# The skip term of two scans: from a scaled copy and an addition to a diagonal matmul in the PSUM sum

## The chip, the cores and the metric

The kernel runs on one core of one Trainium2 chip. The metric is the device time of one execution in microseconds (us), the lower the better. Three executions of the kernel before took 2062.34, 2069.95 and 2072.84 us, median 2069.95 us.

## The reference, cut to what matters

The program computes a small vision tower on 16 images: a tokenizer, a bidirectional state space block (Mamba, one pass forward and one over the flipped sequence) and a mixture of experts. Each layer's result is added to its input. The change touches only the state space block. Per direction, with B images, L positions, D = 64 channels and N = 16 states:

```python
xz = jnp.einsum('bld,ed->ble', x, in_w);  xc, z = jnp.split(xz, 2, axis=-1)
xprev = jnp.pad(xc, ((0, 0), (1, 0), (0, 0)))[:, :-1]
xc = jax.nn.silu(xprev * conv_w[:, 0] + xc * conv_w[:, 1] + conv_b)
dbc = jnp.einsum('bld,ed->ble', xc, xproj_w)
dt = jax.nn.softplus(jnp.einsum('blr,dr->bld', dbc[..., :R], dt_w) + dt_b)
...                                   # h = exp(dt A) h + dt B xc, y = h . C
y = ys.transpose(1, 0, 2) + Dp * xc   # the skip term
y = y * jax.nn.silu(z)
return jnp.einsum('bld,ed->ble', y, out_w)
```

The sequence is three copies of the same 784 tokens. The kernel scans only one copy (785 positions, TC) and works out what the other two copies differ in from the state that is left at the end.

## The kernel before, in words

Three stages run one after the other in one program: `tokenize`, `mamba` (from about 235 us to 1412 us of the span) and `experts`. Only `mamba` is changed.

`mamba` loops over 16 images, two per turn of a hardware loop (`par` 0 and 1). Per image there are 16 tiles, t = 0 to 15. A tile is 8 channels x 16 states on 128 partitions and 786 positions. Tiles 0 to 7 are the forward direction, 8 to 15 the backward one (NJ = 8). The order of the work is written out by hand for each engine, and the engines meet by counting semaphores: `T[...]` count tiles, `S[...]` count steps of an image.

One tile goes through the engines so:
- ACT, `decay` (L894, L897): two exponentials of the time steps `dts`, which ACT's DMA queue (L887) loads by a broadcast of 786 KB from memory into one of four buffers. The load for tile t+4 is issued at tile t.
- PE, `spread_u` (L751): a selection matmul in bf16 puts the input of tile t+2 into PSUM. It waits for the `chs` of tile t.
- DVE: `inputs` (L1047) multiplies that by B for tile t+1, the scan (L1067) runs tile t, L1077 takes the last column, and L1082 multiplies the state by C into `chs`.
- POOL (L718): `cps`, the same for the decay products, which carry the other two copies.
- PE, `sum_y` (L814) adds `chs` over the tiles of a direction into PSUM partitions 0 to 63 of two banks (512 and 273 columns), and `sum_w` (L820) adds `cps` of the tile four before (LAG) into partitions 64 to 127 of the same banks. Their matmuls alternate in the instruction stream.
- ACT evacuates: `keep_y` (L955) after tiles 7 and 15, `keep_w` (L962) after every four tiles.

Between the tiles the same engines prepare image n+1 and finish image n-1, at fixed tiles:
- PE: `conv` (L764) at t = 0, `dt_full` (L780) at 1, `gates` (L773) at 5, `b_or_c` (L791) at 6 to 9, `project` (L807) of the image's result at 12 to 14.
- ACT: `convolved` (L904, a table load and Silu, makes `xc`) at 1, softplus at 2 to 5, `gated` (L913) at 6, copies of B and C (L945) at 7 to 10, `turn_back` (L940) at 9, `skipped` (L950) at 15.
- POOL: softplus sums at 6 and 7, `prepare_u` at 8, `split` (L669) at 9 and 10, and `finish` of the image before: step 0 at t = 1, step 1 at t = 2, steps 2 and 3 at 5, step 4 at 7, step 5 at 9.
- SP: loads and stores, and after `split` the `restack` of the next image's input (12 small transfers).

The skip term before: at t = 15 ACT writes `skip` = xc scaled by D (L950, Identity with a scale per partition); at t = 1 of the next image POOL adds it to `yall` (L687, `finish` step 0), and at t = 2 multiplies the sum by the gate (L691, step 1). The first `sum_y` of a direction (t = 0 and t = 8) opens the PSUM sum with start=True. Before it PE waits for `yev` (that `keep_y` has emptied the banks' lower half), and then in `w_ready` for `cp`, the weights of `sum_w` and `wev` (that `keep_w` has emptied the upper half).

Of the kernel before, what the change touches and what calls it, by code (L numbers as in the profile page):

```python
# [8 lines left out]
ALU = mybir.AluOpType  # L9
ACT = mybir.ActivationFunctionType  # L10
# [4 lines left out]
D = 64  # L15
# [13 lines left out]
TC = NT + 1  # L29
TP = TC + 1  # L30
C0 = 512
DB = 8
NJ = D // DB
TILES = 2 * NJ
# [11 lines left out]
    ("wp1", 128, 128), ("wp1T", 128, 128), ("wp2", 128, 128), ("wp2T", 128, 128),  # L46
    ("cen", 128, 128), ("avg", 128, 128), ("ones1", KF, KF),
    ("inx", 128, 2 * D), ("convw", 128, 2 * D), ("inz", 128, 2 * D),
    ("convb", 128, 1), ("dtb", 128, 1), ("dvec", 128, 1), ("wbc", 128, 2 * 128),
    ("wdtrT", 32, 128), ("wdt", 32, 128), ("alog", 128, TILES),  # L50
    ("ysel", 128, 2 * D - DB), ("mask8", 128, DB), ("wout", 128, 2 * D),
    ("router", 128, 2 * NE), ("ew1", 128, 4 * 128), ("eb1", 128, 4), ("ew2", 128, 4 * D), ("eb2", 32, 4 * D),
# [430 lines left out]
def mamba(nc, ps, sem, w, w3, h_d, hn_d, h2_d, dts_d, wconv, aneg, selbc):  # L483
    LAG = 4
    with ExitStack() as ctx:
        def sb(name, shape, dt=F32):
            return ctx.enter_context(nc.sbuf_tensor(name, shape, dt))
# [5 lines left out]
        xc = [sb(f"xc{k}", [128, TP]) for k in range(2)]  # L493
# [8 lines left out]
        cp = [sb(f"cps{k}", [128, TC]) for k in range(8)]  # L502
        dele = sb("dele", [128, 2, QJ, 2])
        wdel = [sb(f"wdel{k}", [128, QJ * (2 * 32 + DB)]) for k in range(2)]
        skip = sb("skip", [128, TP])
        yall = sb("yall", [128, 3, TP])
        fin = sb("fin", [128, L + 1])
        osb = [sb(f"osb{k}", [128, HT]) for k in range(3)]
# [1 line left out]

        per_tile = ("u_bc", "da", "dap", "dbx", "scan", "dele", "ch", "cp", "y_mm", "w_mm")
        per_image = dict(conv_mm=1, xc0=1, xc=1, z_mm=1, g=1, dt_mm=1, abs=1, relu=1, e=1, t1=1, tm1=1, ln=1,
                         lost=1, tot=1, dt=1, s=1, u0=1, u=1, r1=1, r2=1, dts_out=16, bc_mm=4, bc=4, skip=1,
                         yev=2, wev=8, yd=1, e0=1, wg=2, f=2, out_mm=3, out_done=3, hres_in=32)
        begun = dict(yd=0, e0=0, wg=0, f=0, out_mm=0, out_done=0, hres_in=0, yev=1, wev=4)
        T = {n: sem("m_" + n) for n in per_tile}
        S = {n: sem("m_i_" + n) for n in per_image}
        wdel_done = sem("m_wdel")
# [12 lines left out]
        def img(name, n, c):  # L531
            k = per_image[name]
            return n * k + (2 * k + c)
# [4 lines left out]
        BU, BY, BG = 0, 4, 6  # L538
        ONE = 1000
        CHUNKS = ((0, C0), (C0, TC - C0))  # L540
# [82 lines left out]
        def _(pool):  # L623
# [10 lines left out]
                nc.gpsimd.memset(cp[k][:, :], 0.0)  # L634
            nc.gpsimd.memset(dele[:, :, :, :], 0.0)
            nc.gpsimd.memset(yall[:, :, :], 0.0)
            nc.gpsimd.memset(skip[:, :], 0.0)
            for k in range(2):
                nc.gpsimd.memset(gate[k][:, :], 0.0)
            nc.gpsimd.drain().then_inc(ready, 1)  # L640
# [1 line left out]
            tt = nc.gpsimd.tensor_tensor  # L642
            a0, a1, a2 = (parts[k][:, 0:TC] for k in range(3))
            dt = dtsb[:, 0, 0:TC]
# [36 lines left out]

            def finish(n, k, step):
                g = gate[k]
                if step == 0:
                    pool.wait_ge(S["yev"], img("yev", n, 0))
                    pool.wait_ge(S["skip"], img("skip", n, 0))
                    tt(yall[:, 0, 0:TC], yall[:, 0, 0:TC], skip[:, 0:TC], ALU.add).then_inc(S["yd"], 1)  # L687
                if step == 1:
                    pool.wait_ge(S["yd"], img("yd", n, 0))
                    pool.wait_ge(S["out_mm"], img("out_mm", n, -3))  # L690
                    tt(fin[:, 0:TC], yall[:, 0, 0:TC], g[:, 0:TC], ALU.mult).then_inc(S["e0"], 1)  # L691
                if step in (2, 3):
                    at = TC + NT * (step - 2)
                    pool.wait_ge(S["wev"], img("wev", n, 0))
                    tt(fin[:, at:at + NT], yall[:, step - 1, 1:TC], g[:, 1:TC], ALU.mult).then_inc(S["wg"], 1)
                if step in (4, 5):
                    at, base = TC + NT * (step - 4), 1 + NT * (step - 4)
                    pool.wait_ge(S["e0"], img("e0", n, 0))
                    pool.wait_ge(S["wg"], img("wg", n, step - 5))
                    if step == 5:  # L700
                        pool.wait_ge(S["f"], img("f", n, -1))
                    tt(fin[:, at:at + NT], fin[:, at:at + NT], fin[:, base:base + NT], ALU.add).then_inc(S["f"], 1)
# [6 lines left out]
            with pool.Fori(0, PAIRS) as i:  # L709
                for par in range(2):  # L710
                    n = i * 2 + par
                    for t in range(TILES):
                        k, d = t % 2, t // NJ
                        if t == 0:
                            pool.wait_ge(S["bc"], img("bc", n, 4))
                        pool.wait_ge(T["dap"], tile(n, t))
                        pool.wait_ge(T["w_mm"], tile(n, t - 8))
                        tt(cp[t % 8][:, :], dap[k][:, 1, 0:TC], bcs[par][:, d, 1, 0:TC], ALU.mult)\  # L718
                            .then_inc(T["cp"], 1)
                        if t % QJ == 0:  # L720
                            weigh(n if t > 0 else n - 1, t // QJ - 1 if t > 0 else NQ - 1)
                        if t in (1, 2):
                            finish(n, 1 - par, t - 1)
                        if t == 5:
                            finish(n, 1 - par, 2)
                            finish(n, 1 - par, 3)
                        if t == 6:
                            softplus(n + 1, 0)
                            softplus(n + 1, 1)
                        if t == 7:  # L730
                            softplus(n + 1, 2)
                            finish(n, 1 - par, 4)
                        if t == 8:
                            prepare_u(n + 1, 1 - par)
                        if t in (9, 10):
                            split(n + 1, t - 9)
                        if t == 9:
                            finish(n, 1 - par, 5)
            weigh(B - 1, NQ - 1)
            for step in range(6):  # L740
                finish(B, 1, step)

        @block.tensor
        def _(pe):
# [50 lines left out]
            def project(n, c, before):  # L795
# [12 lines left out]
                                              fin[:, lo:lo + HT] if d == 0 else rev, start=(d == 0), stop=(d == 1))  # L808
                mm.then_inc(S["out_mm"], 1)

            def sum_y(n, t, a):
                at, size = CHUNKS[a]
                lhs = w("ysel")[:, D - DB - DB * (t % NJ):2 * D - DB - DB * (t % NJ)]
                return nc.tensor.matmul(ps[0:64, BY + a, 0:size], lhs, ch[t % 2][:, at:at + size],  # L814
                                        start=(t % NJ == 0), stop=(t % NJ == NJ - 1))

            def sum_w(t, a):
                at, size = CHUNKS[a]
# [4 lines left out]
            def w_ready(n, t):  # L823
                pe.wait_ge(T["cp"], tile(n, t - LAG))
                if (t - LAG) % QJ == 0:
                    q = (t - LAG) // QJ
                    pe.wait_ge(wdel_done, quad(n, q))
                    pe.wait_ge(S["wev"], img("wev", n, 2 * q))
# [15 lines left out]
            with pe.Fori(0, PAIRS) as i:  # L844
                for par in range(2):
                    n = i * 2 + par
                    for t in range(TILES):
                        pe.wait_ge(T["ch"], tile(n, t))
                        if t + 2 < TILES:
                            spread_u(n, t + 2)  # L850
                        else:
                            spread_u(n + 1, t + 2 - TILES)
                        if t % NJ == 0:
                            pe.wait_ge(S["yev"], img("yev", n, t // NJ))
                        w_ready(n, t)
                        sum_y(n, t, 0)
                        sum_w((t - LAG) % TILES, 0)
                        sum_y(n, t, 1).then_inc(T["y_mm"], 1)
                        sum_w((t - LAG) % TILES, 1).then_inc(T["w_mm"], 1)
                        if t == 0:  # L860
                            conv(n + 1)
                        if t == 1:
                            dt_full(n + 1, 1 - par)
                        if t == 5:
                            gates(n + 1)
                        if 6 <= t < 10:
                            b_or_c(n + 1, 1 - par, t - 6)
                        if 12 <= t < 15:
                            project(n, t - 12, img("bc", n + 1, 4))
# [10 lines left out]
        def _(act):  # L880
# [64 lines left out]
                nc.scalar.activation(bcs[k][:, :, which, at:at + size], ps[:, BG:BG + 2, 0:size], ACT.Copy)\  # L945
                    .then_inc(S["bc"], 1)

            def skipped(n, k):
                act.wait_ge(S["yd"], img("yd", n, 0))
                nc.scalar.activation(skip[:, 0:TC], xc[k][:, 0:TC], ACT.Identity, scale=w("dvec")).then_inc(S["skip"], 1)  # L950

            def keep_y(n, d):
                act.wait_ge(T["y_mm"], tile(n, NJ * d + NJ - 1))
                act.wait_ge(S["e0"], img("e0", n, 0))
# [27 lines left out]
            with act.Fori(0, PAIRS) as i:  # L982
                for par in range(2):
                    n = i * 2 + par
                    for t in range(TILES):
# [30 lines left out]
                            b_or_c(n + 1, 1 - par, t - 7)  # L1016
                        if t == 9:
                            turn_back(n + 1)
                        if t == TILES - 1:
                            skipped(n, par)  # L1020
            keep_y(B - 1, 1)
            keep_w(B - 1, 2)
            keep_w(B - 1, 3)
# [494 lines left out]
def pack_weights(a):  # L1518
    p = np.zeros((128, NW), np.float32)

    def put(name, v):
        at, rows, cols = AT[name]
        p[0:rows, at:at + cols] = np.asarray(v).reshape(rows, cols)
# [27 lines left out]
    put("inz", inz)  # L1551
    put("convb", np.concatenate(m("conv_b")))
    put("dtb", np.concatenate(m("dt_b")))
    put("dvec", np.concatenate(m("D")))
    put("wbc", np.concatenate([np.stack([np.repeat(v[NR + NS * k:NR + NS * k + NS].T, DB, axis=1)
                                         for k in range(2)], 1) for v in m("xproj_w")]))
    wdtrT, wdt = np.zeros((32, 128), np.float32), np.zeros((32, 128), np.float32)
# [57 lines left out]
```

## Time and profile before

| | us |
|---|---|
| three executions | 2062.34, 2069.95, 2072.84 |
| the profiled execution, its own time | 2053.56 |
| its span, first to last instruction | 2051.8 |
| busy PE / DVE / ACT / POOL | 1556.5 / 1441.3 / 1369.7 / 1014.3 |
| mean granted TensorE clock | 0.892 of full |

### The profile page before, as it was taken

The numbers are of one execution on the slowest core, as the hardware profiler recorded it, in microseconds if no ns is written. First come the engines' busy times: TensorE is split into PE (matmuls) and PEld (weight loads), VectorE is DVE, ScalarE is ACT, GpSimd is POOL, SyncE is SP. The second block draws the span as 40 slices with busy tenths as digits, with TensorE's granted clock in tenths as the row PEclk, the third lists the DMA queues.
The fourth block names the chain that finished last, engine by engine and source line by source line (L and its number), as shares of the span: only waits on it lengthen the run. The fifth ranks groups of instructions, "written<-read, shape, count | busy, mean of one in ns | idle before, by whom it ended". The sixth has DMA issues, their size and how long they took to land. (4 is left out here: it accounts for less than half of the span.)

```text
span 2051.8 us, 28840 instructions
## 1 busy us (share of the span) xinstructions
PE 1556.5 (76%) x7185; PEld 583.6 (28%) x7185; DVE 1441.3 (70%) x2196; ACT 1369.7 (67%) x1812; POOL 1014.3 (49%) x696
## 2 busy tenths in 40 slices
PE   6777337777777777777777767774899899889988
PEld 3333112222222222222222222222333334334333
DVE  2444128889889898898989898881566666666666
ACT  3666448777787778777877787771556666566556
POOL 2221237768877787767867787672212211221121
PEclk9999758999998998888988899996899999999999
DMA  4221169999999999999999999992454455445445
GB/s 145 86 78 55 47 153 212 235 254 240 248 249 242 247 245 254 231 249 238 244 237 249 238 253 236 247 237 69 164 169 160 153 175 177 143 157 179 163 147 170
DMA packets 131389, 393.67 MB, mean 192 GB/s; under 512 B 18656, under 2 KB 47872, under 8 KB 131072
## 3 DMA queue, kind: packets, MB, share of 16 engines
q10 hardware_dynamic: 37440, 209.28, 43.1%
q1 hardware_dynamic: 93888, 183.81, 30.5%
q14 instruction: 51, 0.42, 0.1%
q8 instruction: 10, 0.16, 0.0%
HBM read 329.26 MB, written 43.23 MB: 182 GB/s over the span
## 5 line engine op out<-in xcount | busy, mean ns | idle before, releaser
L718 POOL TENSOR_TENSOR cps<-dap,bcs 128x785 f32<-128x785 f32 x256 | 474.4, 1858 | 226.6 <-ACT dap L897 221.1
L814 PE MATMUL ps<-chs,wsb 128*64 128x512 f32 (+1 forms) x1024 | 456.1, 574 | 69.2 <-ACT yall L962 68.8
L1067 DVE TENSOR_TENSOR_SCAN ps<-dap,ps 128x786 f32<-128x786 f32 x256 | 458.8, 1792 | 59.5 <-ACT dap L894 59.3
L820 PE MATMUL ps<-cps,wdel 128*64 128x512 f32 (+1 forms) x1040 | 461.8, 573 | 2.7 <-ACT yall L962 2.7
L894 ACT ACTIVATE dap<-dts,aneg 128x786 f32<-128x786 f32 x257 | 242.8, 945 | 118.7 <-DMA dts<-dts_d 97.9
L1047 DVE TENSOR_TENSOR ps<-ps,bcs 128x786 f32<-128x786 f32 x257 | 247.7, 964 | 83.7 <-PE ps L751 82.3
L1202 POOL TENSOR_TENSOR xn<-cene,rse 128x294 f32<-128x294 f32 x68 | 50.4, 763 | 512.5 <-ACT rse L1344 512.5
L751 PE MATMUL ps<-stack,selbc 96*128 96x512 bf16 (+1 forms) x516 | 143.0, 360 | 203.1 <-DVE chs L1082 193.4
L1355 ACT ACTIVATE hid<-ps,wsb 128x588 f32<-128x588 f32 x257 | 188.3, 745 | 139.0 <-PE ps L1268 138.5
L897 ACT ACTIVATE dap<-dts,aneg 128x786 f32<-128x786 f32 x257 | 241.0, 938 | 53.4 <-POOL cps L718 53.4
L1082 DVE TENSOR_TENSOR chs<-ps,bcs 128x785 f32<-128x785 f32 x256 | 247.3, 966 | 0.0
L1268 PE MATMUL ps<-xn,wsb 64*128 64x294 f32 x1036 | 203.6, 471 | 44.3 <-ACT hid L1355 44.3
L814 PEld LDWEIGHTS ps<-chs,wsb 128*64 128x64 f32 x1024 | 131.2, 149 | 342.5 <-issue 238.1
L1477 DVE TENSOR_TENSOR hsc<-cb,hid 128x588 f32<-128x588 f32 x257 | 199.0, 774 | 41.8 <-ACT hid L1355 38.7
L1282 PE MATMUL ps<-hsc,wsb 128*64 128x294 f32 x1024 | 186.6, 443 | 0.0
L820 PEld LDWEIGHTS ps<-cps,wdel 128*64 128x64 f32 x1040 | 133.2, 149 | 6.0 <-issue 5.5
L751 PEld LDWEIGHTS ps<-stack,selbc 96*128 96x128 bf16 x516 | 32.6, 98 | 357.4 <-DVE chs L1082 271.5
L1268 PEld LDWEIGHTS ps<-xn,wsb 64*128 64x128 f32 x1036 | 80.4, 190 | 136.4 <-ACT hid L1355 89.2
L962 ACT ACTIVATE yall<-ps 32x785 f32<-32x785 f32 x132 | 107.9, 818 | 8.9 <-PE ps L820 5.6
L166 POOL TENSOR_TENSOR xsq<-xin 96x1568 f32<-96x1568 f32 x16 | 45.5, 2860 | 137.2 <-DMA xin<-x_dram 137.2
L791 PE MATMUL ps<-xc,wsb 64*128 64x274 f32 (+1 forms) x272 | 76.8, 647 | 36.6 <-ACT bcs L945 28.1
L807 PE MATMUL ps<-fin,wsb 128*64 128x392 f32 x408 | 96.8, 608 | 9.0 <-issue 9.0
(172 smaller groups left out, 2421.5 us busy)
## 6 DMA issues: line engine op xcount, KB each, us to landing
dts<-dts_d ACTq DMA_DIRECT2D x260, 786.0 KB, 11.1
cb<-comb_d SPq DMA_DIRECT2D x264, 294.0 KB, 5.2
stack<-parts SPq DMA_DIRECT2D x204, 98.2 KB, 10.3
dts_d<-dtsb SPq DMA_DIRECT2D x17, 786.0 KB, 11.0
hx<-h_d SPq DMA_DIRECT2D x72, 147.0 KB, 4.9
h_d<-osb SPq DMA_DIRECT2D x102, 98.0 KB, 14.2
xin<-x_dram SPq DMA_DIRECT2D x16, 588.0 KB, 5.4
out_dram<-oute SPq DMA_DIRECT2D x64, 147.0 KB, 2.4
```

Source lines behind the costliest of these rows:

```text
L718: tt(cp[t % 8][:, :], dap[k][:, 1, 0:TC], bcs[par][:, d, 1, 0:TC], ALU.mult)\
L814: return nc.tensor.matmul(ps[0:64, BY + a, 0:size], lhs, ch[t % 2][:, at:at + size], start=(t % NJ == 0), stop=(t % NJ == NJ - 1))
L820: return nc.tensor.matmul(ps[64:128, BY + a, 0:size], wdel[t // QJ % 2][:, 64 * j:64 * j + 64], cp[t % 8][:, at:at + size], start=(j == 0) ...
L894: nc.scalar.activation(dap[k][:, 0, :], dts[t % 4][:, 0, :], ACT.Exp, scale=aneg[:, t:t + 1])\
L897: nc.scalar.activation(dap[k][:, 1, :], dts[t % 4][:, 1, :], ACT.Exp, scale=aneg[:, t:t + 1])\
L1047: nc.vector.tensor_tensor(x, x, bcs[par][:, t // NJ, 0, :], ALU.mult).then_inc(T["dbx"], 1)
L1067: nc.vector.tensor_tensor_scan(x, dap[k][:, 0, :], x, 0.0, ALU.mult, ALU.add)\
L1082: nc.vector.tensor_tensor(ch[k][:, :], x[:, 0:TC], bcs[par][:, d, 1, 0:TC], ALU.mult)\
L1268: mm = nc.tensor.matmul(ps[:, BH + 2 * (s % 2) + im, 0:CK], w3("ew1", 4)[rows, q, :], xn[k][rows, :], start=True, stop=True)
L1282: mm = nc.tensor.matmul(ps[64 * im:64 * im + 64, BO, 0:CK], w3("ew2", 4)[:, q, :], scaled[s % 4][:, im, :], start=False, stop=(q == NQE - 1))
L1355: nc.scalar.activation(hid[s % 4][:, :, :], ps[:, b:b + 2, 0:CK], ACT.Gelu, bias=w("eb1")[:, q:q + 1]).then_inc(S["hid"], 1)
L1477: nc.vector.tensor_tensor(scaled[g % 4][:, :, :], cb[b][g % STEPS][:, :, :], hid[g % 4][:, :, :], ALU.mult)\
```

## The change

The vector D becomes a 128 x 128 diagonal matrix `dmat` in the packed weights (127 columns more). `start_y` multiplies `xc` by the half of it that belongs to the direction, and opens the PSUM sum; `sum_y` then always accumulates. `skip`, its memset, ACT's `skipped` and POOL's step 0 go, with the semaphores `skip` and `yd`. POOL's step 1 moves from t = 2 to t = 1.

```diff
-    ("convb", 128, 1), ("dtb", 128, 1), ("dvec", 128, 1), ("wbc", 128, 2 * 128),
+    ("convb", 128, 1), ("dtb", 128, 1), ("dmat", 128, 2 * D), ("wbc", 128, 2 * 128),
...
-            nc.gpsimd.memset(skip[:, :], 0.0)
...
             def finish(n, k, step):
                 g = gate[k]
-                if step == 0:
+                if step == 1:
                     pool.wait_ge(S["yev"], img("yev", n, 0))
-                    pool.wait_ge(S["skip"], img("skip", n, 0))
-                    tt(yall[:, 0, 0:TC], yall[:, 0, 0:TC], skip[:, 0:TC], ALU.add).then_inc(S["yd"], 1)
-                if step == 1:
-                    pool.wait_ge(S["yd"], img("yd", n, 0))
                     pool.wait_ge(S["out_mm"], img("out_mm", n, -3))
                     tt(fin[:, 0:TC], yall[:, 0, 0:TC], g[:, 0:TC], ALU.mult).then_inc(S["e0"], 1)
...
-                        if t in (1, 2):
-                            finish(n, 1 - par, t - 1)
+                        if t == 1:
+                            finish(n, 1 - par, 1)
...
+            def start_y(d, k, a):
+                at, size = CHUNKS[a]
+                nc.tensor.matmul(ps[0:64, BY + a, 0:size], w("dmat")[:, D * d:D * d + D],
+                                 xc[k][:, at:at + size], start=True, stop=False)
+
             def sum_y(n, t, a):
...
-                                        start=(t % NJ == 0), stop=(t % NJ == NJ - 1))
+                                        start=False, stop=(t % NJ == NJ - 1))
...
                         if t % NJ == 0:
                             pe.wait_ge(S["yev"], img("yev", n, t // NJ))
+                            for a in range(2):
+                                start_y(t // NJ, par, a)
                         w_ready(n, t)
                         sum_y(n, t, 0)
...
-            def skipped(n, k):
-                act.wait_ge(S["yd"], img("yd", n, 0))
-                nc.scalar.activation(skip[:, 0:TC], xc[k][:, 0:TC], ACT.Identity, scale=w("dvec")).then_inc(S["skip"], 1)
...
-                        if t == TILES - 1:
-                            skipped(n, par)
...
-    put("dvec", np.concatenate(m("D")))
+    put("dmat", np.diag(np.concatenate(m("D"))))
```

## Rows read from the trace of the kernel before

**Rows 1.** The page, part 1: busy time, share of the span, instructions.

```profile
PE 1556.5 (76%) x7185; PEld 583.6 (28%) x7185; DVE 1441.3 (70%) x2196; ACT 1369.7 (67%) x1812; POOL 1014.3 (49%) x696
```

**Rows 2.** Windows, 15 stretches of one image: length, busy by engine, clock, DMA share, GB/s.

```profile
...
433.52:501.68 68.16, 49.52 (x222) 15.91 (x220) 60.14 (x69) 52.03 (x61) 51.60 (x34) 0.90 1.01 244
501.68:567.19 65.51, 48.07 (x222) 15.66 (x220) 60.06 (x70) 52.09 (x61) 49.87 (x31) 0.92 1.03 247
...
768.23:836.36 68.13, 51.02 (x222) 16.12 (x220) 60.18 (x70) 52.13 (x61) 51.62 (x34) 0.85 1.02 245
...
sum 1013.69, PE 747.26 PEld 239.70 DVE 902.02 ACT 782.20 POOL 764.72; mean PE 49.82 PEld 15.98 DVE 60.13 ACT 52.15 POOL 50.98
```

**Rows 3.** Waits: engine and line, releaser: us in total, times, longest.

```profile
...
ACT dap L894 <- DMA dts<-dts_d: 97.9, 53, 4.5
...
DVE ps L1047 <- PE ps L751: 82.3, 36, 23.1
...
DVE ps L1067 <- ACT dap L894: 59.3, 66, 2.1
...
POOL parts L669 <- ACT parts L940: 51.6, 17, 6.6
```

**Rows 4.** Timeline, ACT and POOL from tile 15 on: start, length, instruction, [idle before].

```profile
766.35 0.94 ACT L950 ACTIVATE skip<-xc,wsb 128x785 f32<-128x785 f32 x1
769.54 0.95 ACT L894 ACTIVATE dap<-dts,aneg 128x786 f32<-128x786 f32 x1 [2.25 <-DMA dts<-dts_d]
...
773.29 1.86 POOL L687 TENSOR_TENSOR yall<-yall,skip 128x785 f32<-128x785 f32 x1
776.25 1.86 POOL L718 TENSOR_TENSOR cps<-dap,bcs 128x785 f32<-128x785 f32 x1 [1.10 <-ACT dap L897]
```

**Rows 5.** Timeline of PE, convolution at full clock, image at 501.68.

```profile
508.61 0.59 PE L764 MATMUL ps<-hf,wconv 128*64 128x512 f32 x1
...
509.04 0.39 PE L764 MATMUL ps<-hf,wconv 128*64 128x273 f32 x1
```

**Rows 6.** Timeline of PE, ACT and DVE, first tiles of the image at 433.52.

```profile
440.29 0.64 PE L814 MATMUL ps<-chs,wsb 128*64 128x512 f32 x1 [1.57 <-ACT yall L962]
...
443.22 1.06 PE L764 MATMUL ps<-hf,wconv 128*64 128x512 f32 x1
...
444.07 0.54 PE L764 MATMUL ps<-hf,wconv 128*64 128x273 f32 x1
...
444.89 0.92 ACT L904 ACTIVATE xc<-ps,wsb 128x785 f32<-128x785 f32 x1 [1.22 <-PE ps L764]
...
445.33 0.98 DVE L1047 TENSOR_TENSOR ps<-ps,bcs 128x786 f32<-128x786 f32 x1 [1.97 <-PE ps L751]
```

**Rows 7.** Windows of the same image (columns of rows 2).

```profile
...
441.10:444.30 3.20, 3.20 (x12) 1.19 (x10) 2.26 (x2) 2.55 (x3) 2.20 (x2) 0.50 1.03 306
```

**Rows 8.** Line L764, who waited for it: us, times.

```profile
...
  ACT xc L904: 11.2, 7
```

**Rows 9.** Timeline, ninth tile to fifteenth, the image at 433.52.

```profile
473.89 0.51 PE L751 MATMUL ps<-stack,selbc 96*128 96x512 bf16 x2 [2.94 <-DVE chs L1082]
...
476.46 2.08 PE L791 MATMUL ps<-xc,wsb 64*128 64x512 f32 x4
...
478.58 1.02 ACT L945 ACTIVATE bcs<-ps 128x1024 f32<-128x1024 f32 x1 [2.01 <-PE ps L791]
...
479.77 1.50 POOL L669 TENSOR_TENSOR parts<-parts 128x786 f32<-128x786 f32 x1 [2.03 <-ACT parts L940]
...
488.18 0.95 ACT L897 ACTIVATE dap<-dts,aneg 128x786 f32<-128x786 f32 x1 [1.47 <-POOL cps L718]
...
495.85 0.98 DVE L1047 TENSOR_TENSOR ps<-ps,bcs 128x786 f32<-128x786 f32 x1 [2.22 <-PE ps L751]
```

**Rows 10.** Timeline of POOL, set-up of the scans.

```profile
247.27 0.75 POOL L637 MEMSET skip<- 128x786 f32 x1
```

**Rows 11.** DMA issues: engine, count, KB each, us to landing.

```profile
...
wsb<-w_dram SPq DMA_DIRECT2D x1, 2122.0 KB, 9.1
```

More of the change, by code:

```diff
@@ L504, in mamba @@
         wdel = [sb(f"wdel{k}", [128, QJ * (2 * 32 + DB)]) for k in range(2)]
-        skip = sb("skip", [128, TP])
         yall = sb("yall", [128, 3, TP])
@@ L512, in mamba @@
         per_image = dict(conv_mm=1, xc0=1, xc=1, z_mm=1, g=1, dt_mm=1, abs=1, relu=1, e=1, t1=1, tm1=1, ln=1,
-                         lost=1, tot=1, dt=1, s=1, u0=1, u=1, r1=1, r2=1, dts_out=16, bc_mm=4, bc=4, skip=1,
-                         yev=2, wev=8, yd=1, e0=1, wg=2, f=2, out_mm=3, out_done=3, hres_in=32)
-        begun = dict(yd=0, e0=0, wg=0, f=0, out_mm=0, out_done=0, hres_in=0, yev=1, wev=4)
+                         lost=1, tot=1, dt=1, s=1, u0=1, u=1, r1=1, r2=1, dts_out=16, bc_mm=4, bc=4,
+                         yev=2, wev=8, e0=1, wg=2, f=2, out_mm=3, out_done=3, hres_in=32)
+        begun = dict(e0=0, wg=0, f=0, out_mm=0, out_done=0, hres_in=0, yev=1, wev=4)
         T = {n: sem("m_" + n) for n in per_tile}
@@ L739, in _ @@
             weigh(B - 1, NQ - 1)
-            for step in range(6):
+            for step in range(1, 6):
                 finish(B, 1, step)
```

## The prediction, made before the changed kernel was run

> **What bounds the kernel now.** I read the busy shares first: no engine is busy for more than 76% of the span [rows 1], so no single engine sets the time. The changed stage is 16 near-equal images, so the view that counts is the table of windows with one stretch per image. Fifteen stretches take 1013.69 us, 67.58 us each; in each of them DVE is busy for 60.1 us and ACT for 52.1, POOL for 51.0 [rows 2]. DVE is the backbone, and some 7.5 us per image are waits of DVE. The reader is to see two further things there. The stretches come in kinds: most take about 68.1 us and a few about 65.5 with the same DVE work. And the DMA share is 1.01 to 1.03 in all of them, so the transfers run beside everything with next to nothing spare.
>
> The table of waits says what ends DVE's waits: 82.3 us for the spread of PE (23.1 of them once, before the first image) and 59.3 us for ACT's decay [rows 3]. Behind them stand ACT's 97.9 us for the broadcast loads and POOL's 51.6 us for `turn_back` [rows 3]. The timeline of one image then gives the two chains on which this forecast rests.
>
> First chain, start of an image: PE's sums of tile 0, then the convolution, then ACT's `xc`, then ACT's next decay, then scan 3. In the image at 433.52, PE waits 1.57 us for `keep_w` before the sums at 440.29; just after it the clock granted is 0.50, the 1.2 GHz level [rows 7], and one pass over 512 columns takes 443.22 to 444.07, 0.85 us [rows 6], where it takes 508.61 to 509.04, 0.43 us, at full clock [rows 5]. ACT waits 1.22 us for the convolution and DVE 1.97 us for the spread behind it [rows 6]. Seven of the 16 images have that wait of ACT, 11.2 us together [rows 8]. The others have it not.
>
> Second chain, middle of an image: PE's spread at 473.89 (tile 8), the sums of tile 8, `b_or_c` at 476.46; ACT has waited 2.01 us for it at 478.58; `turn_back` follows; POOL has waited 2.03 us for that at 479.77; POOL then works through `split`, `finish` and the `cps` that it owes; ACT's decay of tile 13 waits 1.47 us for those at 488.18; `keep_w` comes next on ACT, PE's sums and `project` wait for it, and DVE waits 2.22 us for the spread at 495.85 [rows 9]. Every link shows a wait, so a delay at tile 8 comes out at the end of the image in full. The 51.6 us of POOL in 17 waits [rows 3] say that this holds for all images.
>
> **What the change removes.** ACT's `skip`, 0.94 us an image, stands at 766.35; ACT is done at 767.3 and then waits 2.25 us for a load [rows 4]. Without it ACT waits 3.1 us. Worth 0; if that load came early it would be worth up to 0.94 x 16 = 15 us. POOL's addition, 1.86 us at 773.29, is followed by the next `cps` and 1.10 us of idle time that ACT's decay ends [rows 4]; without it POOL waits 2.9 us. Worth 0 too: the gate multiplication moves a tile forward into idle time, and nothing waits for it (`project` reads it 11 tiles later). So 45 us of busy time go from ACT and POOL, and the path keeps its length. In the last image the addition isn't on the path either: the multiplications behind `keep_w` come later than it. The memset of `skip` is a link of the set-up on POOL that releases all engines: -0.75 us, once [rows 10].
>
> **What it adds.** Per direction two matmuls, 785 columns, each in two passes like all float32 ones here. No row shows a lone 128 x 64 one in this place; the convolution's are the nearest, of the same shape, with 0.43 us for 512 columns [rows 5]: 2 x 0.43 x 785/512 = 1.32 us. At the low clock it is 2 x 0.85 x 785/512 = 2.61 us [rows 6]. It runs alone, where `sum_y` and `sum_w` share their time on separate halves of the array; so its whole length counts. Below 1.32 us nothing in the rows allows, unless it fills a wait.
>
> At tile 8 nothing hides it. PE is behind: the 2.94 us of waiting for `chs` lie before the spread at 473.89, and `keep_y` and `keep_w` are done by then. From the spread to `b_or_c` the stream has no gap [rows 9]. The low clock falls there either way for a stretch that starts at the same moment, so the work pushed back is done at full clock: +1.32 us an image by the second chain, 16 x 1.32 = +21.1 us. Queued behind on PE are the sums, `b_or_c` and the spread of tile 11, and for that DVE waits at once, but this is the same delay and not a second one. Ends: 0, if the low clock goes away or DMA sets the pace, and 2.61 x 16 = 42 us.
>
> At tile 0 `start_y` stands after the wait for `yev` and ahead of the one for `keep_w`. In the seven slow-start images it fills 1.32 us of the 1.57 us in which PE idles [rows 6]. I take it that PE then doesn't fall to the low clock there, and ACT's wait of 1.6 us each goes: -11.2 us [rows 8]. What is late next is the DMA: the loads of the first decays land no earlier, so no more than ACT's wait is gained, not DVE's larger one. The ends are 0 and -11.2 (a gain of DVE's whole 1.97 us would be -14). In the nine other images PE doesn't wait as long and the convolution shifts by up to 1.32 us, where ACT has a table load as cover; I take 0.4 us each, +3.6 us, between 0 and 12.
>
> The weights grow by 127 columns, 65 KB on 2122 KB in 9.1 us [rows 11]: +0.3 us.
>
> Sum: 21.1 - 11.2 + 3.6 - 0.75 + 0.3 = +13.0 us. The profiled execution took 2053.56 us, 16.4 below the median; with the change it would take 2066.6. Added to the median of 2069.95: **2083 us**, 0.6% slower. A measurement of this kernel tells about 0.5%, 10 us, from no change.
>
> **Rivals.** (1) The clock gains more than the stream loses. For it: the images of 65.5 us do the same work, and their mean clock is the highest, 0.92 against 0.85 and 0.90 [rows 2]; busier PE at two more places could turn all into that kind. Such an image would take 65.51 + 1.32 = 66.8; with the low stretch at tile 8 gone too (1.6 us as at tile 0), 65.2. Against 67.58 that is -0.8 to -2.4 us, 16 images -12 to -38; I take the upper third, -19: 2051 us. Against it: the low stretch of tile 8 follows an idle time ahead of `start_y`, which stays. The Trainium skill, TensorE: Matmul & The Clock Gate, Part 1 ("What's actually happening"), has it that "the default state is throttled, and activity releases the throttle"; by that rule filling gaps pays, and the rows of tile 0 agree.
>
> (2) DMA sets the pace. For it: the shares above 1 [rows 2] and 97.9 us of ACT waiting for loads [rows 3]. Then what PE adds at tile 8 falls beside transfers that are late anyway, and what the first tiles gain isn't seen: 2069.95 - 0.75 + 0.3 = 2069.5 us, no change. Against it: images of 65.5 us with the same bytes (247 GB/s) [rows 2].
>
> (3) `start_y` runs at the low clock at tile 8 and keeps the clock low, and at tile 0 gains nothing: 16 x 2.61 = +42 us, 2112 us. It decides if low stretches follow the added matmuls instead of preceding them.
>
> **How the numbers follow.** Forecast 0.47; rival 1 0.20; rival 2 0.23; rival 3 0.10. Faster by over 0.5% is rival 1: 0.20. Within 0.5% is rival 2 and a small part of the forecast (0.04): 0.27. Slower: 0.43 + 0.10 = 0.53. Range 2052 to 2104: it takes in the forecast, rival 2, the nearer half of rival 1 and a third of rival 3. The forecast's own range is 2073 to 2098.
>
> **What would show it.** Right: ACT's and POOL's idle time grows by what they lose, 15 and 30 us; POOL's wait for `turn_back` grows from 3.0 (51.6/17) to about 4.3 us an image, from tile 8 to `b_or_c` PE takes 1.3 us more, and DVE waits more for the spreads of tiles 11 and 15; ACT's wait for the convolution falls from 11.2 us towards 0, and the granted clock is full around tile 1. Wrong: images of 66 us or less with a mean clock above 0.92 (rival 1); images of the same length with POOL's wait longer and ACT's wait for loads shorter (rival 2); low clock in the stretches that hold `start_y` (rival 3).

## The result, and the profile after

| | before | after |
|---|---|---|
| median, lowest to highest (us, 4 executions each) | 2067.7, 2062.34 to 2072.84 | 2091.13, 2088.7 to 2100.35 |
| the profiled execution, its own time / span | 2053.56 / 2051.8 | 2091.95 / 2090.2 |
| mean granted clock | 0.892 | 0.873 |

The ratio is 1.0148, 95% interval 1.0114 to 1.0182: the kernel got 1.1 to 1.8% slower. I had forecast 2083 us, 0.6% slower. The direction came, the size is more than double: +30 us by the ratio against +13. A ratio with its interval isn't the quotient of the two medians, which is 1.0113 here (23.4 us); comparisons with the kernel before go by the ratio.

Page of the changed kernel, part 1, against [rows 1]:

```profile
PE 1621.5 (78%) x7313; PEld 614.3 (29%) x7313; DVE 1439.5 (69%) x2196; ACT 1355.2 (65%) x1796; POOL 983.6 (47%) x678
```

ACT lost 14.5 us and POOL 30.7, as said. PE got 65 us busier, though 32 times 1.32 us is only 42. Windows of the changed kernel (columns of [rows 2]): four images in a row, and the 15 images from the first scan to the start of the last image.

```profile
715.65:785.87 70.22, 53.78 (x230) 17.89 (x228) 60.05 (x69) 52.79 (x62) 49.34 (x31) 0.85 1.02 240
785.87:855.60 69.73, 53.49 (x230) 17.73 (x228) 60.30 (x69) 49.50 (x59) 49.40 (x31) 0.85 0.99 231
855.60:925.83 70.23, 53.78 (x230) 17.87 (x228) 60.06 (x69) 52.74 (x62) 49.33 (x31) 0.85 1.02 241
925.83:995.55 69.72, 53.48 (x230) 17.73 (x228) 60.29 (x69) 49.69 (x59) 49.42 (x31) 0.85 0.99 232
296.01:1345.66 1049.65, 803.30 (x3414) 266.58 (x3416) 902.67 (x1021) 765.14 (x897) 736.57 (x463) 0.85 1.00 234
```

And the same 15 images of the kernel before:

```profile
298.18:1312.28 1014.10, 747.69 (x3294) 239.78 (x3296) 901.84 (x1020) 777.64 (x910) 762.75 (x478) 0.88 1.02 242
```

The mean image went from 67.61 to 69.98 us. The mix of 65.5 and 68.1 us is gone: the images now take 70.2 and 69.7 us in strict turn, to a tenth. DVE's busy time is the same to 1 us, so the whole 35.5 us are waits. The mean clock fell from 0.88 to 0.85: with two levels, 1 and 0.5, the low one held for 2 x 0.12 = 24% of an image before, about 16 us, and 30% now, 21 us. Waits of the changed kernel (columns of [rows 3]):

```profile
DVE ps L1042 <- PE ps L745: 119.3, 49, 23.5
...
POOL parts L667 <- ACT parts L941: 76.2, 17, 6.5
...
DVE ps L1062 <- ACT dap L895: 59.3, 64, 2.1
ACT dap L898 <- POOL cps L712: 58.8, 32, 2.2
ACT dap L895 <- DVE dele L1072: 58.6, 18, 7.0
...
ACT dap L895 <- DMA dts<-dts_d: 52.7, 23, 4.1
```

DVE waits 37 us longer for the spreads than in [rows 3], where it had 82.3, and as long as before for ACT (59.3 both times). POOL waits 24.6 us longer for `turn_back`. ACT waits 45.2 us less for the broadcast loads (97.9 before). That last line is the one to keep in mind: ACT is held up by its loads much less than before.

Added up by place from DVE's timelines over all 16 images, from the first scan on, the waits in us (the places are the main ones, the last row has all):

| DVE's wait before | kernel before | changed kernel |
|---|---|---|
| tiles 2 and 3 | 28.6 | 31.7 |
| tile 8 | 35.1 | 35.9 |
| tile 11 | 6.5 | 30.6 |
| tiles 14 and 15 | 41.2 | 50.5 |
| all | 118.6 | 155.6 |

Timeline of PE in the changed kernel, tile 8 of the image at 715.65, against the first rows of [rows 9]:

```profile
754.54 0.51 PE L745 MATMUL ps<-stack,selbc 96*128 96x512 bf16 x2 [2.94 <-DVE chs L1077]
754.97 2.42 PE L807 MATMUL ps<-xc,wsb 128*64 128x512 f32 x3
...
759.42 1.13 PE L785 MATMUL ps<-xc,wsb 64*128 64x512 f32 x4
760.48 0.52 PE L745 MATMUL ps<-stack,selbc 96*128 96x512 bf16 x2
```

From the spread of tile 8 to `b_or_c` it is now 4.88 us, 2.57 before. But `b_or_c` itself runs at full clock now, 1.13 us for 2.08. From spread to spread it is 5.94 us against 4.58: +1.36, the 1.32 of the sum. The added matmul takes the low clock that its successors had before. This is one of two kinds of image. In the images of 69.7 us the low clock covers `start_y` and all the sums behind it, and it is 6.92 us from spread to spread (image at 785.87), where the kernel before has 5.58 in its like (image at 837.30). Over 15 images the mean went from 5.00 to 6.39 us, +1.39. DVE sees the delay at once, and again at the end of the image (timeline of DVE, same image, against the last row of [rows 9]):

```profile
761.03 0.98 DVE L1042 TENSOR_TENSOR ps<-ps,bcs 128x786 f32<-128x786 f32 x1 [1.43 <-PE ps L745]
...
779.10 0.98 DVE L1042 TENSOR_TENSOR ps<-ps,bcs 128x786 f32<-128x786 f32 x1 [3.45 <-PE ps L745]
```

The 3.45 us have their own cause: PE's sums of tile 12 and `project` ran at the low clock from end to end here (772.89 to 778.32, 5.43 us), where the kernel before took 4.23 from 490.87 to 495.10. And at tile 0, timeline of PE in the same image, against [rows 6]:

```profile
719.40 0.51 PE L745 MATMUL ps<-stack,selbc 96*128 96x512 bf16 x2 [2.49 <-DVE chs L1077]
719.84 1.50 PE L807 MATMUL ps<-xc,wsb 128*64 128x512 f32 x3
...
723.40 1.01 PE L758 MATMUL ps<-hb,wconv 128*64 128x512 f32 x1
...
725.64 0.52 PE L745 MATMUL ps<-stack,selbc 96*128 96x512 bf16 x2
```

There is no wait for `keep_w` here that `start_y` could fill: ACT's last `keep_w` ends at 719.85, where `start_y` starts (timeline of ACT, same image).

```profile
718.19 1.66 ACT L959 ACTIVATE yall<-ps 32x785 f32<-32x785 f32 x2
```

In every image behind the first it ends at most 0.4 us after `start_y` starts. In the kernel before PE waited for it for up to 2.6 us, and with halved loads (below) not at all. The clock falls all the same. Windows of the changed kernel, PE's wait of 2.49 us for `chs` and the matmuls behind it, and the same matmuls one image later:

```profile
717.00:719.30 2.30, 0.00 (x0) 0.00 (x0) 2.30 (x5) 2.23 (x4) 1.82 (x2) 1.00 1.02 212
719.90:724.00 4.10, 4.10 (x14) 1.90 (x15) 4.10 (x5) 3.07 (x3) 2.75 (x2) 0.61 1.03 268
...
789.90:795.80 5.90, 5.90 (x32) 2.38 (x30) 5.88 (x8) 4.33 (x6) 1.96 (x2) 1.00 1.02 262
```

The next image has the same wait for `chs`, 2.49 us, and the clock stays full. Yet ACT waits for the convolution there too (timeline of ACT, image at 785.87), because `start_y` stands ahead of it:

```profile
794.28 0.92 ACT L905 ACTIVATE xc<-ps,wsb 128x785 f32<-128x785 f32 x1 [1.50 <-PE ps L758]
```

ACT's wait for the convolution, 11.2 us in 7 images before [rows 8], is now (line L758, who waited for it):

```profile
  ACT xc L905: 30.8, 16
```

### The profile page after: what moved, and what is told of

It reads as the page before. It is cut to its first block and busy times, and to the rows that moved or that the text cites. A ratio compares the mean times of both kernels' runs of the same rounds, so it can differ in the third digit from the quotient of the medians.

```text
span 2090.2 us, 29043 instructions
## 1 busy us (share of the span) xinstructions
PE 1621.5 (78%) x7313; PEld 614.3 (29%) x7313; DVE 1439.5 (69%) x2196; ACT 1355.2 (65%) x1796; POOL 983.6 (47%) x678
## 5 line engine op out<-in xcount | busy, mean ns | idle before, releaser
L813 PE MATMUL ps<-chs,wsb 128*64 128x512 f32 (+1 forms) x1024 | 470.7, 590 | 54.7 <-ACT yall L959 54.7
L1062 DVE TENSOR_TENSOR_SCAN ps<-dap,ps 128x786 f32<-128x786 f32 x256 | 459.1, 1793 | 59.4 <-ACT dap L895 59.3
L819 PE MATMUL ps<-cps,wdel 128*64 128x512 f32 (+1 forms) x1040 | 486.1, 599 | 2.7 <-ACT yall L959 2.7
L1197 POOL TENSOR_TENSOR xn<-cene,rse 128x294 f32<-128x294 f32 x68 | 50.5, 764 | 514.0 <-ACT rse L1339 514.0
L813 PEld LDWEIGHTS ps<-chs,wsb 128*64 128x64 f32 x1024 | 141.1, 156 | 337.3 <-issue 253.0
L1472 DVE TENSOR_TENSOR hsc<-cb,hid 128x588 f32<-128x588 f32 x257 | 199.0, 775 | 41.9 <-ACT hid L1350 38.7
L819 PEld LDWEIGHTS ps<-cps,wdel 128*64 128x64 f32 x1040 | 139.6, 156 | 7.3 <-issue 7.0
L946 ACT ACTIVATE bcs<-ps 128x1024 f32<-128x1024 f32 x68 | 55.6, 818 | 67.5 <-PE ps L785 67.1
L801 PE MATMUL ps<-fin,wsb 128*64 128x392 f32 x408 | 90.9, 575 | 9.0 <-issue 9.0
```

The source lines that it names most:

```text
L819: return nc.tensor.matmul(ps[64:128, BY + a, 0:size], wdel[t // QJ % 2][:, 64 * j:64 * j + 64], cp[t % 8][:, at:at + size], start=(j == 0) ...
L1062: nc.vector.tensor_tensor_scan(x, dap[k][:, 0, :], x, 0.0, ALU.mult, ALU.add)\
L1472: nc.vector.tensor_tensor(scaled[g % 4][:, :, :], cb[b][g % STEPS][:, :, :], hid[g % 4][:, :, :], ALU.mult)\
```

## The experiments

Two theories of the excess stood against each other at first: the two added matmuls cost more than their own length because the images come to stand otherwise against the clock, or the removal itself did harm. From the fall of ACT's wait for loads a third came: the loads had set part of the pace before, and part of the added work is swallowed by that. All ratios are to the kernel before, run on the same chip in turn.

**The removal alone.**

```diff
                             pe.wait_ge(S["yev"], img("yev", n, t // NJ))
-                            for a in range(2):
-                                start_y(t // NJ, par, a)
```

with `sum_y` opening the sum again.

> The changed kernel without start_y: the skip term is left out altogether, sum_y opens the sum again. Theory 1 (the time is in the added matmuls): the removed work was off the path, so this runs as the kernel before less the memset, ratio 0.995 to 1.002, and POOL's idle time is 30 us longer. Rival (the removal itself moved something, POOL's gate multiplication a tile earlier or ACT's free slot, and shifted the images against the clock): ratio 1.005 or more.

Measured: 2065.54 us, ratio 1.0039, interval 0.9989 to 1.0089; 67.87 us an image, where the kernel before has 67.61. The interval is wide and holds the upper part of the first theory's band (0.995 to 1.002) and part of the rival's (1.005 or more), so it shows only this much: the removal brings no gain that can be seen, and at most 0.9% of the 1.5% lost. It didn't alter the kind of images either: they are a mix of 65 and 68 us as before, with some of 71. Its waits have ACT's for loads at 109.0 us and POOL's for `turn_back` at 48.1, as before the change.

**Each half alone, with whole loads.** `start_y` for one direction only, the other direction's sum opened by `sum_y`:

```diff
+                            if t // NJ == 1:          # the other kernel: == 0
                                 for a in range(2):
                                     start_y(t // NJ, par, a)
```

> start_y only for the second direction (tile 8); the first direction's skip term is left out. Theory 1, both halves of the forecast: tile 8 alone costs 1.32 us an image, 16 x 1.32 = 21 us, ratio 1.010, with POOL's wait for turn_back up by 21 us or so. Rival (tile 8's matmuls are done beside the DMA's pace and the loss is at tile 0): ratio 1.000 to 1.003.

> start_y only for the first direction (tile 0); the second direction's skip term is left out. Forecast's term: it fills PE's wait, ACT's wait for the convolution goes, -11 us, ratio 0.995. Rival A (it stands in front of the convolution and delays it, no matter what the clock does): up to 1.32 x 16 = 21 us slower, ratio up to 1.010, ACT's wait for the convolution 20 us or more. Rival B (neither alone loses; the loss of 0.7 us at tile 0 comes only when the images are longer by tile 8 and stand otherwise against the clock): ratio within 0.997 to 1.003 and ACT's wait for the convolution at or below 11 us.

Measured: tile 8 alone 2073.72 us, ratio 1.0044 (1.0014 to 1.0074); tile 0 alone 2071.95 us, ratio 1.0037 (1.0005 to 1.0068). Both halves are slower than the kernel before; together they would make 1.0081, and the whole change made 1.0148. Both hold the removal too, so against the removal alone the ratios tell neither from none; the medians lie 8.2 and 6.4 us above its 2065.54. The gain at tile 0 that I had forecast (0.995) isn't there: the interval lies above 1, and ACT's wait for the convolution is 11.3 us, as before; ratio and wait lie nearest to rival B's. Tile 8's ratio lies between the theory's 1.010 and the rival's 1.000 to 1.003. In the profiles the images take 68.61 us (tile 8) and 68.41 (tile 0). Waits of the kernel with tile 8 alone have POOL's for `turn_back` at 70.4 us for the 51.6 of the kernel before, +18.8, near the 21.1 of the sum; but the time went up by 0.4% only, 9 us. Something took a part back.

**The loads taken away.** Each broadcast load brings half of its bytes:

```diff
-                rows = dts_d[page, DB * t:DB * t + DB, :].unsqueeze(0).to_broadcast([NS, DB, 2 * TP])
+                rows = dts_d[page, DB * t:DB * t + DB, 0:TP].unsqueeze(0).to_broadcast([NS, DB, TP])
...
-                nc.scalar.activation(dap[k][:, 1, :], dts[t % 4][:, 1, :], ACT.Exp, scale=aneg[:, t:t + 1])\
+                nc.scalar.activation(dap[k][:, 1, :], dts[t % 4][:, 0, :], ACT.Exp, scale=aneg[:, t:t + 1])\
```

> The kernel before, but each broadcast load brings only the time steps and not their running sum (393 KB in place of 786), and both exponentials read the time steps; so the results of the copies two and three are wrong. It takes half of the largest transfer away. Theory D (the loads hold the kernel before at its pace of 67.6 us an image, which is why parts of the change are swallowed): images get shorter by 1 us or more, ratio 0.985 or less, and ACT's wait for loads is near 0. Theory C (clock alone; loads are late only because nobody needs them sooner): images stay at 67 to 68.3 us, ratio 0.995 to 1.005.

> The changed kernel with the same halved loads. To be read against the run before it: Theory D (the loads had slack to give, so each half of the change cost only part of its 1.3 us) expects the difference between the two with halved loads to be at least the full one at tile 8, 1.3 us or more an image, and larger than the sum of the two halves measured with whole loads (1.05 us). Theory C (the pair of directions shifts the images into a pattern with more low clock) expects images of 69.7 to 70.2 us again, with low-clock stretches of about 20 us in each, since its ACT waits for loads are only 52.7 us and not on the path.

Measured: the kernel before comes down to 2010.97 us, ratio 0.9713 (0.9655 to 0.9771). The changed one stays at 2091.42 us, ratio 1.011 (1.0048 to 1.0173). Windows of the kernel before with halved loads:

```profile
686.46:751.29 64.83, 48.00 (x222) 15.86 (x220) 59.85 (x70) 52.03 (x62) 51.11 (x32) 0.92 0.62 155
...
295.63:1270.06 974.43, 720.05 (x3294) 237.22 (x3296) 898.13 (x1020) 781.82 (x917) 769.42 (x482) 0.92 0.61 155
```

and of the changed kernel with halved loads:

```profile
711.04:781.27 70.23, 53.80 (x230) 17.94 (x228) 60.07 (x69) 51.18 (x61) 49.34 (x31) 0.85 0.56 143
...
291.89:1341.06 1049.17, 803.30 (x3414) 266.90 (x3416) 902.65 (x1021) 768.74 (x902) 741.76 (x467) 0.85 0.58 144
```

This pair settles much of the question. The kernel before was held back by its loads: with half of them every image behind the first takes 64.8 us, 64.96 in the mean of 15, 2.65 us less. The mean clock rises with it, 0.88 to 0.92, so the 2.65 us hold both. The changed kernel isn't held by loads at all: 69.94 against 69.98 us, the same two lengths in turn. So the change costs 5.0 us an image against the pace of the engines, and the loads, which already cost the kernel before 2.65 of that, leave 2.4 to be seen. By place, DVE's waits went with halved loads from 1.6 us to 31.3 before tiles 2 and 3, from 29.2 to 35.9 before tile 8, from 0 to 30.6 before tile 11 and from 42.2 to 50.3 before tiles 14 and 15: the first tiles lose as much as tile 11 here, some 30 us each, which the whole loads hid.

**Each half with halved loads.**

> start_y for the second direction only (tile 8; the first direction's skip term is left out), with halved loads (the exponentials both read the time steps, so copies two and three are wrong). The kernel before has 64.96 us an image with halved loads, the changed one 69.94. If tile 8 is paid in full once the loads don't hide it, and the clock does nothing more, images take 64.96 + 1.32 = 66.3 us. If the longer image also falls into a pattern with more low clock, they take 67.5 us or more: 68.27, as most with whole loads, would say so.

> start_y for the first direction only (tile 0; the second direction's skip term is left out), with halved loads. Without loads in the way PE doesn't wait for keep_w at tile 0, so it has nothing to fill there. If the convolution is delayed by 1.32 us and ACT with it, up to 66.3 us an image; if ACT's table load covers it, 65.0 to 65.5; with more low clock, 67.5 or more.

Measured: 2061.48 us (ratio 1.0015, 0.9989 to 1.0041) and 2062.46 us (1.0001, 0.9972 to 1.0029), by the medians 50 and 51 us more than the 2010.97 of the kernel before with halved loads. Windows of tile 8 alone:

```profile
705.94:774.20 68.26, 51.20 (x226) 16.86 (x224) 60.06 (x70) 51.18 (x61) 49.34 (x31) 0.87 0.57 147
...
295.33:1320.33 1025.00, 767.52 (x3354) 252.67 (x3356) 900.75 (x1020) 769.30 (x903) 742.25 (x467) 0.87 0.58 147
```

and of tile 0 alone:

```profile
771.11:839.42 68.31, 52.27 (x226) 16.84 (x224) 60.30 (x70) 51.20 (x61) 49.44 (x31) 0.85 0.59 147
...
290.67:1317.24 1026.57, 785.22 (x3354) 252.69 (x3356) 904.32 (x1020) 769.23 (x902) 742.77 (x467) 0.85 0.58 147
```

Each half makes an image 3.4 us longer, 68.3 for 64.96, for matmuls of 1.32 us at full clock. The rest goes with the clock: 0.92 without either, 0.87 and 0.85 with one. In time at the low level, that is about 10 us of an image against 17 and 20. What a place costs changes with it: from the spread of tile 8 to the next it is 4.65 us without either half, 6.55 with tile 8 alone, and 5.50 with tile 0 alone, which adds nothing there. At tile 0 the delay is plain, since the clock is full in both (timelines of ACT, the kernel before in the image at 686.46 and tile 0 alone in the image at 771.11, both with halved loads):

```profile
693.55 0.92 ACT L904 ACTIVATE xc<-ps,wsb 128x785 f32<-128x785 f32 x1
...
779.52 0.92 ACT L906 ACTIVATE xc<-ps,wsb 128x785 f32<-128x785 f32 x1 [1.50 <-PE ps L758]
```

That is 7.09 and 8.41 us behind the image's first scan: the 1.32 us of `start_y` reach ACT in full. Both halves together cost 5.0 and not 6.8. So the price of an added matmul isn't a constant here: the images fall into a repeating pattern of waits and low clock (64.8; 68.3; 70.2 and 69.7), and an addition moves them from one pattern to the next.

**The clock held up.** Matmuls that do nothing useful in PE's waits: two of 512 columns before the first tile's `chs` (with two waits of their own, for a free bank), and one that adds zeros to the open sum behind tiles 2, 3, 10 and 11.

```diff
+                        if t == 0:
+                            fill_first(n)      # 2 x matmul(ps[:, BG, 0:C0], w("cen"), xc[0][:, 0:C0])
                         pe.wait_ge(T["ch"], tile(n, t))
...
+                        for _ in range({2: 1, 3: 1, 10: 1, 11: 1}.get(t, 0)):
+                            fill_y(par)        # matmul(ps[0:64, BY, 0:C0], nought, xc[k][:, 0:C0], start=False)
```

> The kernel before with matmuls that do nothing useful put into the waits of PE: two of 512 columns before the first tile's chs, and one of 512 columns that adds zeros to the open sum after tiles 2, 3, 10 and 11. Theory C (low clock after PE's waits costs time): fewer low stretches, mean clock of the profile above 0.92, ACT's waits for gates and convolution fall (36.8 us before), images near 65.5 us, ratio 0.97 to 0.99. Rival (the clock isn't what holds the images, or the fillers cost what they give): ratio 0.995 to 1.01.

> The changed kernel with the same fillers. Theory C: the pattern of the changed kernel (70.2 and 69.7 us in turn, about 20 us of low clock in each) breaks, and although PE has more to do than ever the images come down to 66.5 to 68 us, ratio to the kernel before 0.985 to 1.005. Rival (PE's stream is simply too long where the matmuls stand): ratio 1.015 or more, since each filler is further work ahead of the same instructions.

Measured: the kernel before with fillers 2057.85 us, ratio 0.9956 (0.9923 to 0.999), a small gain where I had expected 1 to 3%: its profile has 67.51 us an image for 67.61, though the mean clock rose from 0.88 to 0.92. The changed kernel with fillers 2073.79 us, ratio 1.0046 (1.0016 to 1.0076), a third of the loss of the changed kernel, with more work on PE than ever. Windows of the latter:

```profile
707.70:775.93 68.23, 56.05 (x242) 18.48 (x240) 60.22 (x69) 51.64 (x60) 49.06 (x32) 0.92 1.03 243
...
295.51:1321.77 1026.26, 838.86 (x3594) 282.41 (x3594) 902.13 (x1020) 765.91 (x896) 736.01 (x463) 0.91 1.02 239
```

68.42 us an image for 69.98, a little above the 66.5 to 68 that I had expected, mean clock 0.91 for 0.85; ACT waits 117.3 us for loads again. So with more work on PE and the clock held up, each changed image gets 1.6 us shorter. That the loads are the next bound, and the reason why the kernel before gains only 0.4%, fits ACT's waits but isn't shown: no run has fillers and halved loads, and most of these images take 68.1 to 68.3 us, the length that the two halves have with halved loads.

**The matmuls moved into waits.** Same arithmetic, but `start_y` accumulates behind the sums of tiles 2 and 10, where PE waits 2.0 and 1.5 us for the next `chs`, and `sum_y` opens the sum again:

```diff
-                            for a in range(2):
-                                start_y(t // NJ, par, a)
...
+                        if t in (2, 10):
+                            for a in range(2):
+                                start_y(t // NJ, par, a)       # start=False
```

> The same arithmetic as the changed kernel, but the diagonal matmuls accumulate in the middle of a direction: behind the sums of tile 2 and of tile 10, where PE waits 2.0 and 1.5 us for the next chs. Theory 1: 1.32 us fits both gaps, so the cost at tile 8 is gone and ACT and POOL keep their savings: as the kernel before, ratio 0.99 to 1.003. Rival (any added PE time is paid for wherever it stands, or the clock makes up the difference): ratio 1.01 and more.

> The diagonal matmuls behind tiles 2 and 10, with halved loads. If the two gaps really hold them, images take 64.9 to 65.1 us as in the kernel before with halved loads, ratio 0.97 to 0.975. If the earlier result (ratio 0.999) only came from the loads hiding them, 66 us or more, ratio 0.985 or more.

Measured: 2058.49 us, ratio 0.9989 (0.9959 to 1.0018), with whole loads; 2009.06 us, ratio 0.9776 (0.9736 to 0.9816), with halved ones, the same as the 2010.97 us of the kernel before so treated (its ratio, 0.9713, has an interval that overlaps). Windows of the moved version with halved loads:

```profile
679.96:744.80 64.84, 50.59 (x230) 16.92 (x228) 59.85 (x70) 51.19 (x61) 49.39 (x31) 0.92 0.60 155
...
288.45:1263.63 975.18, 759.67 (x3414) 253.98 (x3416) 898.13 (x1021) 769.54 (x903) 743.08 (x467) 0.92 0.60 155
```

65.01 us an image, 64.96 without the matmuls: here 2.6 us of PE work cost 0.05. The removal is in this version too. So what the change lost was lost by the place of its matmuls. The gap version keeps ACT's 15 and POOL's 30 us of freed time, and takes 1.6% less time than the changed kernel by the two medians. It isn't measurably faster than the kernel before: what it frees wasn't on the path.

**Both together**, the gap version with fillers at tiles 0, 3 and 11:

> A version to beat both, with whole loads and complete arithmetic: diagonal matmuls behind tiles 2 and 10, fillers of 512 columns before the first tile's chs (two) and behind tiles 3 and 11 (one each, adding zeros). Theory: the clock stays up and the loads are the only bound left, which the kernel before meets too in half of its images: 66.8 to 67.4 us an image, ratio 0.988 to 0.998. If the loads bind in every image already, ratio 0.998 to 1.002; a ratio above 1.003 says that the fillers cost more than they give.

Measured: 2057.41 us, ratio 0.9984 (0.9955 to 1.0013). No gain to tell from none, and its images (67.94 us in the profile, from the third to the tenth 71 and 65 in turn) aren't the steady 66.8 to 67.4 that I had expected. Of all versions with whole loads, only the kernel before with fillers, 0.9956, is measurably faster than the kernel before, by 0.1 to 0.8%.

## Why the forecast was too small

- *The removed work is worth 0.* Nothing contradicts it: ACT's and POOL's busy time fell by 14.5 and 30.7 us, and the removal alone isn't faster (1.0039, wide interval).
- *Tile 8 costs 1.32 us on PE's stream.* Right at the place: 5.94 us from spread to spread for 4.58 (though to `b_or_c` it is +2.31, and not the 1.3 of the sign that I had named), and POOL's wait for `turn_back` went up 24.6 us for a forecast 21.1. Mis-sized as a term of the sum. In the changed kernel DVE's waits before tile 11 rose by 24.1 us and those before tiles 14 and 15 by 9.3 on top; I had said that the second was the same delay as the first. It is, but for the low stretch that now also covers tile 12 and `project` in every second image. So the term of +21.1 us came out at +33, read by place; with halved loads the same two places rose by 38.7 us. Alone it isn't a constant either: 9 us by the ratio with whole loads, and 3.4 us an image, 54 us, with halved ones.
- *Tile 0 gains 11.2 us and costs 3.6.* This step failed, in its sign. DVE's waits before tiles 2 and 3 rose by 3.2 us, ACT's wait for the convolution from 11.2 to 30.8. Three things in it were wrong. First, the 1.57 us of waiting for `keep_w` that `start_y` was to fill come with the whole loads (with halved ones no image of the kernel before has such a wait); in the changed kernel `keep_w` is done when `start_y` starts (719.85 and 719.84), and there is nothing to fill. Second, ACT's table load doesn't cover what stands ahead of the convolution: at full clock ACT still waits 1.50 us, and with halved loads its `xc` comes 8.41 us behind the first scan for 7.09. The term of 0.4 us an image is 1.3 us. Third, I tied the low clock to the wait for `keep_w`. In the changed kernel it falls without that wait in every second image, and in the others, behind the same 2.49 us of waiting for `chs`, it doesn't; what decides is open. Besides, the 11.2 us aren't seven waits of 1.6: 4.0 us of them are the first image's, where PE doesn't wait for `keep_w`. The kernel with tile 0 alone is slower, 1.0037, and by 3.4 us an image with halved loads.
- *The memset (-0.75) and the weights (+0.3)*: too small to be seen in any run.
- *How the terms add.* The sum took each term as if the others didn't matter. With halved loads the halves cost 3.4 and 3.4 us an image apart and 5.0 together; with whole loads 0.44 and 0.37% apart and 1.48% together. The second comes from the loads, which already cost the kernel before 2.65 us an image. The first goes with the time at the low clock (10 us an image without either, 17 and 20 with one, 20 with both); that the clock is the cause there is argued, not shown.

That 2091 us lies in the forecast's own range of 2073 to 2098 is luck in part. Against the kernel before with halved loads the change costs 5.0 us an image, 80 us, far more than the 3 to 28 us of that range; the whole loads hid more than half of it, and the sum has no term for that.

Of the rivals, the one that DMA sets the pace was true of the kernel before, by 2.65 us an image, and I gave it up for an argument that doesn't hold: that some images take 65.5 us with the same bytes. With halved loads all take 64.8, so single short images had proved nothing about the mean; why single ones are short with whole loads isn't shown. That the changed kernel would stay within that cover was wrong. The third rival, `start_y` at the low clock and no gain at tile 0, has the facts of both places on its side, but not its price: from spread to spread tile 8 grew by 1.36 us in one kind of image and by 1.34 in the other, and not by 2.61. The first rival's rule, from the Trainium skill, TensorE: Matmul & The Clock Gate, Part 1 ("What's actually happening"), that activity releases the throttle, is borne out by the fillers (mean clock 0.85 to 0.91). `start_y` brought no such gain: with it the mean clock fell from 0.88 to 0.85.

What stays open: why a given length of image settles in its pattern, and so what a further addition at some other tile would cost. The runs show the patterns and their lengths, not a rule that gives them in advance.

## What to carry to other kernels

Work that is moved to an engine which is idle for a quarter of the time isn't free by that; here it was free only ahead of a wait that stays when the work is there. Look in its timeline for such a wait, longer than the new work, and ask what it comes from: the wait for `keep_w` was there with whole loads in the kernel before, and gone after the change. Put the work ahead of it; behind it, the same 2.6 us an image cost 1.5% here, and ahead of one nothing. Before adding up terms, take away the largest transfer once: if the kernel gets faster, as by 2.9% here, small costs and gains on the engines can be partly swallowed, and two nearly harmless halves can make a costly whole.

## What the runs showed of the hardware

- With the loads halved, the DMA share fell from 1.02 to 0.61 and the kernel before became steady, 64.82 to 64.87 us an image from the second on. With whole loads its images vary from 65.03 to 70.75 us. The share of 1.02 had been no more than a hint in the table; the halved load made it a measured 2.65 us.
- The stage falls into repeating patterns: 64.8 us an image (mean clock 0.92) and 68.3 (0.87 and 0.85) with halved loads, and 70.2 with 69.7 (0.85). The changed kernel held its pattern whether it waited for loads or not.
- A low-clock stretch can be passed on: with `start_y` in it, `b_or_c` behind it took 1.13 us in place of 2.08, and the stream as a whole was late by the added work at full clock, 1.36 us in one kind of image and 1.34 in the other for a reckoned 1.32. With halved loads it was 1.90 (6.55 for 4.65), so this is no rule.
- The same wait of PE, 2.49 us at tile 0, was followed by a clock of 0.61 in one image of the changed kernel and of 1.00 in the next.
